# VectorE reads constant and biased columns from a PSUM bank instead of SBUF

### What does this kernel compute?

```python
e = item_emb[uv_adjacency]            # 4096 x 64 rows out of 100000
r = rating_emb[ratings]               # 5 different rows
p = user_emb[nodes]
x = relu(concatenate([e, r], -1) @ w1 + b1)
x = relu(x @ w2 + b2)
pb = broadcast_to(p[:, None, :], x.shape)
a = relu(concatenate([x, pb], -1) @ wa1 + ba1)
a = relu(a @ wa2 + ba2)
logits = (a @ wa3 + ba3)[..., 0]
attn = softmax(logits, axis=-1)
return einsum('nk,nkd->nd', attn, x)
```

### Which lines change?

In `ps_m`, one bank of PSUM, columns 129 and 130 to 133 now hold copies of the constants `C_RATING` and `C_ROW`, written once in the setup. The one-hot compare and the mask of the sums read these copies. `user_split` adds the bias in place in PSUM, and `user_s` and `user_st` are made from the biased columns there; the tile `user_x` is gone. The multiply for `user_s` becomes a `tensor_scalar`. Since TensorE writes other columns of the same bank, it has three more waits on the one-hot's semaphore, and on VectorE the mask, the reciprocal and `user_split` come ahead of the one-hot in their round. The one-hots stay in rounds 2, 6, 10 and 14.

```diff
-R_ONEHOT = 2
+R_ONEHOTS = (2, 6, 10, 14)
...
-        user_x = sb("user_x", [P, 2, D])
...
-        ps_den = ps_m[:, P:P + 1]
+        ps_den, ps_rating = ps_m[:, P:P + 1], ps_m[:, P + 1:P + 2]
+        ps_row = ps_m[:, P + 2:P + 2 + QT]
...
+            step(nc.vector.tensor_copy(ps_rating, cst[:, C_RATING:C_RATING + 1]))
+            step(nc.vector.tensor_copy(ps_row, cst[:, C_ROW:C_ROW + QT]))
...
                 nc.vector.tensor_tensor(
                     onehot[:, q % 2, :], rate_raw[:, q, :],
-                    cst[:, C_RATING:C_RATING + 1].broadcast_to([P, TILE]), ALU.is_equal
+                    ps_rating.broadcast_to([P, TILE]), ALU.is_equal
                 ).then_inc(s_onehot, 1)
...
                 nc.vector.tensor_tensor(
-                    user_x[:], ps_uw.rearrange("p (h d) -> p h d", h=2),
+                    ps_uw.rearrange("p (h d) -> p h d", h=2),
+                    ps_uw.rearrange("p (h d) -> p h d", h=2),
                     ba1_all[:].rearrange("p (a d) -> p a d", a=1).broadcast_to([P, 2, D]), ALU.add
                 ).then_inc(s_ux, 1)
                 dve.wait_ge(s_ux, g + 1)
-                nc.vector.tensor_tensor(
-                    user_s[:].rearrange("p h d -> p (h d)"),
-                    user_x[:].rearrange("p h d -> p (h d)"),
-                    cst[:, C_SGN + 1:C_SGN + 2].broadcast_to([P, 2 * D]), ALU.mult
-                ).then_inc(s_us, 1)
+                nc.vector.tensor_scalar(user_s[:].rearrange("p h d -> p (h d)"), ps_uw,
+                                        cst[:, C_SGN + 1:C_SGN + 2], None, ALU.mult
+                                        ).then_inc(s_us, 1)
...
                 nc.vector.scalar_tensor_tensor(
-                    user_st[:, half, :], user_x[:, half, :], cst[:, C_LO + 1:C_LO + 2],
-                    user_s[:, half, :], ALU.mult, ALU.add).then_inc(s_ust, 1)
+                    user_st[:, half, :], ps_uw[:, D * half:D * half + D],
+                    cst[:, C_LO + 1:C_LO + 2], user_s[:, half, :], ALU.mult, ALU.add
+                ).then_inc(s_ust, 1)
...
-                                cst[:, C_ROW:C_ROW + QT].rearrange("p (b q a) -> p b q a", a=1, b=1)
-                                .broadcast_to(shape), ALU.mult).then_inc(s_den_w, 1)
+                                ps_row.rearrange("p (b q a) -> p b q a", a=1, b=1)
+                                .broadcast_to(shape), ALU.mult).then_inc(s_den_w, 1)
...
                         pe.wait_ge(s_sum, done(g, r, LAG_SUM + 1))
                         if group_live(g, 0):
+                            pe.wait_ge(s_onehot, g * GQ + 4)
                             pe.wait_ge(s_utc, g + 1)
...
                         pe.wait_ge(s_den_w, g)
+                        if group_live(g, 0):
+                            pe.wait_ge(s_onehot, g * GQ + 3)
...
                         pe.wait_ge(s_ux, g + 1)
+                        pe.wait_ge(s_onehot, g * GQ + 4)
                         transpose_user(g + 1)
```

More of the change, by code:

```diff
@@ L565, in item_offsets, with make_onehot @@
                                         ).then_inc(s_x_off, 1)
-            def make_onehot(g, q, more):
+            def make_onehot(g, q):
                 dve.wait_ge(s_rate, (g + 1) * 16 * QT)
@@ L598, in _ @@
             user_join(0, 1)
-            make_onehot(0, 0, True)
+            make_onehot(0, 0)
             def group(g, rounds):
@@ L639, in group @@
                                                        ).then_inc(s_a1_lo, 1)
-                    if r % QT == R_ONEHOT:
-                        q = (r // QT + 1) % GQ
+                    if group_live(g, 1):
+                        if r == R_DEN_W:
+                            dve.wait_ge(s_den, g * GQ)
+                            shape = [P, GQ, QT, NPT]
+                            nc.vector.tensor_tensor(
+                                den_w[:], den[:].rearrange("p k (a n) -> p k a n", a=1).broadcast_to(shape),
+                                ps_row.rearrange("p (b q a) -> p b q a", a=1, b=1)
+                                .broadcast_to(shape), ALU.mult).then_inc(s_den_w, 1)
+                        if r == R_RDEN:
+                            dve.wait_ge(s_den_t, g)
+                            if group_live(g, 2):
+                                dve.wait_ge(s_out_c, g - 1)
+                            nc.vector.reciprocal(rden[:], ps_den).then_inc(s_rden, 1)
+                    if r == R_PX and has_next:
+                        user_split(g + 1)
+                    if r in R_ONEHOTS:
+                        q = (R_ONEHOTS.index(r) + 1) % GQ
                         if q and group_live(g, 0):
-                            make_onehot(g, q, True)
+                            make_onehot(g, q)
                         if not q and has_next:
-                            make_onehot(g + 1, q, True)
+                            make_onehot(g + 1, q)
                     if r == R_HALF0 and group_live(g, 0) and group_live(g, -2):
@@ L655, in group @@
                         item_offsets(g + 1)
-                    if r == R_PX and has_next:
-                        user_split(g + 1)
                     if r == R_USER0 and has_next:
```

### What does the profiler show before the change?

One profiled execution on the slowest core, in us unless ns is written; L12 is line 12 of the kernel. 1 busy time (PEld: TensorE's weight loads), 2 busy tenths in 40 slices (PEclk: granted clock), 3 DMA queues, 4 the chain that ended last, 5 costly groups with the idle time before them and its releaser, 6 DMA issues. The chain is left out here.

```text
span 2576.1 us, 50705 instructions
## 1 busy us (share of the span) xinstructions
PE 2430.4 (94%) x9987; PEld 1503.4 (58%) x9987; DVE 2097.9 (81%) x3634; ACT 1437.8 (56%) x2402; POOL 1918.2 (74%) x2022
## 2 busy tenths in 40 slices
PE   5999999999999999999999999999999999999997
PEld 3656566565665555656566565656565665565664
DVE  4878788787888878878788787888887888787887
ACT  2655565555555555555565555655555555555554
POOL 7777777777777777777777777777777777777772
PEclk9999999999999999999999999999999999999998
DMA  3222222222222222222222222222222222222220
GB/s 97 61 61 62 61 56 61 61 61 60 56 61 61 60 60 62 56 60 61 60 61 58 59 61 60 60 62 56 60 62 59 61 57 61 61 61 60 61 57 24
DMA packets 116803, 154.48 MB, mean 60 GB/s; under 512 B 65831, under 2 KB 79086, under 8 KB 116494
## 3 DMA queue, kind: packets, MB, share of 16 engines
q0 software_dynamic: 64576, 132.38, 19.6%
q1 hardware_dynamic: 46094, 18.96, 4.1%
q10 hardware_dynamic: 5952, 1.54, 0.3%
HBM read 150.60 MB, written 2.10 MB: 59 GB/s over the span
## 5 line engine op out<-in xcount | busy, mean ns | idle before, releaser
L401 POOL DMA_INDIRECT gathered<-in_item_emb,idx x2017 | 1916.9, 950 | 615.6 <-issue 604.9
L637 DVE SCALAR_TENSOR_TENSOR a_lo<-ps_a,a_hi 128x512 fp32r<-128x512 f32 x512 | 351.4, 686 | 279.5 <-ACT a_hi L486 277.1
L474 ACT ACTIVATE x_hi<-ps_l 128x512 fp32r<-128x512 f32 x512 | 303.9, 594 | 489.1 <-PE ps_l L790 487.2
L788 PE MATMUL ps_l<-e,w_f 128*128 128x512 f32 x1024 | 543.9, 614 | 10.0 <-DVE x_lo L622 7.4
L820 PE MATMUL ps_a<-x,wa_f 128*128 128x512 f32 x1024 | 523.4, 592 | 2.1 <-DVE a_lo L637 2.1
L480 ACT ACTIVATE x<-ps_l,b_col 128x512 f32<-128x512 f32 x512 | 350.7, 685 | 235.4 <-PE ps_l L714 225.6
L606 DVE COPY e<-ps_t 128x512 f32<-128x512 f32 x512 | 349.5, 683 | 85.4 <-PE ps_t L771 83.3
L790 PE MATMUL ps_l<-onehot,rating_st 128*128 128x512 f32 x512 | 414.6, 810 | 0.0
L622 DVE SCALAR_TENSOR_TENSOR x_lo<-ps_l,x_hi 128x512 fp32r<-128x512 f32 x512 | 350.8, 685 | 76.6 <-ACT x_hi L474 75.3
L822 PE MATMUL ps_a<-ind,user_st 128*128 128x512 f32 x512 | 408.2, 797 | 0.0
L771 PE MATMUL ps_t<-cst,gathered 128*128 128x128 f32 x2017 | 314.5, 278 | 95.8 <-DMA gathered<-in_item_emb,idx 92.4
(11 more groups left out here) (66 smaller groups left out, 2565.3 us busy)
## 6 DMA issues: line engine op xcount, KB each, us to landing
user_rows<-in_user_emb SPq DMA_DIRECT2D x3968, 0.5 KB
gathered_x<-in_item_emb ACTq DMA_DIRECT2D x2976, 0.5 KB
gathered<-in_item_emb,idx POOLq DMA_INDIRECT x2017
gathered_x<-in_item_emb SPq DMA_DIRECT2D x992, 0.5 KB
rate_raw<-in_ratings SPq DMA_DIRECT2D x128, 80.0 KB
idx<-in_edge_idx SPq DMA_DIRECT2D x128, 8.0 KB
x<-in_node_of_edge SPq DMA_DIRECT2D x1, 2048.0 KB, 13.6
out_rows_dram<-out_rows SPq DMA_DIRECT2D x32, 64.0 KB
```

Source lines behind the costliest of these rows:

```text
L401: return nc.gpsimd.indirect_dma_start(out=dst, out_offset=None, in_=table, in_offset=bass.IndirectOffsetOnAxis(ap=index, axis=0))
L637: nc.vector.scalar_tensor_tensor(a1_lo[:, k, :], ps_a1[:], 0.0, a1_hi[:, k, :], ALU.max, ALU.subtract).then_inc(s_a1_lo, 1)
L788: nc.tensor.matmul(ps_l1[:], w1_f[:, 0, :], e[:, t % 2, :], start=True, stop=False)
```

### How long did it take before?

| | |
|---|---|
| time, median of 3 runs | 2575.14 us (2574.53 to 2577.07) |
| the profiled execution: time, span | 2577.94 us, 2576.1 us |
| TensorE matmul busy | 2430.4 us, 94% |
| VectorE busy | 2097.9 us, 81% |
| ScalarE busy | 1437.8 us, 56% |
| GpSimd busy | 1918.2 us, 74% |
| item gathers, L401 | 2017 with the user gather, mean 950 ns; idle before them 615.6 us, of it 604.9 us "issue" |
| one-hot, L570 | 128, mean 682 ns |
| user_x, L578; user_s, L583 | 32 each, mean 412 and 426 ns |
| user_st, L592; den_w, L695 | 64 and 32, mean 339 and 286 ns |
| granted TensorE clock | 0.986 of full speed |

### What was expected?

The prediction took GpSimd's back-to-back gathers as the bound: 2575 us minus 11 us of lengthened gathers, with the drain unchanged at about 40 us, gives 2564 us, range 2561 to 2571.

### Faster or slower?

The kernel needs nearly the same time, 0.31% less.

The changed kernel takes 2568.18 us (median of 7 runs, 2566.59 to 2570.43) beside 2576.64 us (median of 7, 2574.53 to 2578.12) before. The ratio is 0.9969, with a 95% interval of 0.9958 to 0.9980: 8.5 us or 0.3% faster.

A forecast was written before the change was run, and what follows sets the result against it.

The forecast's parts named there:

- GpSimd sets the pace, though TensorE is busier: Whole kernel: gathers follow each other without waiting for another engine, 2016 steps of 1.2556 us; TensorE waits 84.7 us for rows.
- The long gathers come from two SBUF inputs on VectorE: In the loop: VectorE instructions with both inputs in SBUF keep GpSimd off SBUF; the change removes one input from each.
- a gather of 1.48 us: Loop gather taken as typical of the long ones, 0.54 us too much, while VectorE ran a one-hot and then user_s.
- 11 us of lengthened gathers go: Gathers' path: of about 15 us that gathers ran long, 1.7 stay in setup, perhaps 2 are other causes, 11 go.
- an undisturbed step of 1.248 us: Gather-to-gather step from 13 early steps, 4.44 to 20.66 us; 2016 of them would take some 2516 us, against 2531.21.
- The 2 us set aside for other causes: Part of the 15 us of long gathers, perhaps 2 us, that the change was expected to leave.
- The stretch after the last gather stays at about 40 us: End of the kernel: the drain after the last gather stays as it is, about 40 us.
- the 2575 that the forecast started from: Time of the kernel before, in us, from which the forecast subtracted 11 us; also the no-change outcome.
- VectorE has made the one-hot before TensorE's new waits for it: Three new waits per group normally fall after the one-hot is made; slower case: 1 us each, 96 us, ending at 2585.
- TensorE's room: TensorE's 84.7 us of waiting for gathered rows in 2200 us; would take up the new waits at no cost.

### Why was the prediction right, and where a step missed?

The main cause: a GpSimd gather that starts while VectorE runs an instruction with both inputs in SBUF is held back until about the end of that instruction, and the gathers, which follow each other without rest, set the pace of the kernel. One that began 0.08 us into a one-hot ran 0.48 us too long, one that began 0.42 us into it 0.13 us. The change takes one SBUF input from all these instructions. A pair of kernels shows it alone: with an extra instruction of one-hot size ahead of each one-hot, its constant read from PSUM, the kernel took 2568.05 us and no gather in the loop was long; with that constant read from SBUF, and all else the same, 2576.65 us, with 8.9 us of lengthened gathers.

- *GpSimd sets the pace, though TensorE is busier.* Right, except for the last group. The gathers' busy time fell by 9.9 us, the last gather started 10.0 us earlier, and the time fell by 8.5 us, while VectorE and TensorE had as much work as before. With 64 us of VectorE work added, but no operand in the gathers' way, the time did not move. But in the last 130 us of the changed kernel TensorE never waited for gathered rows again, so there the gathers are not the pace.
- *The long gathers come from two SBUF inputs on VectorE.* Right, and narrower than forecast. What counts is whether the gather's start falls inside the instruction. A one-hot that started 0.2 us into a gather did nothing; one that began 0.99 us into a gather made the next 0.30 us late, and one at 1.23 us made it 0.54 us late. The forecast called a gather of 1.48 us, 0.54 too much, a typical one; it is the longest of the loop, and the mean of the 46 long ones is 0.24 us too much. It also put that gather down to the one-hot and the `user_s` behind it; the one-hot alone does it, since a gather at 900.04 us with no `user_s` near, which began 0.08 us into its one-hot, took 1.43 us. The Trainium skill, "SBUF — State Buffer", section "Who interferes with whom", says that a VectorE instruction with two SBUF inputs contends with a GpSimd instruction that reads SBUF, and not with one that only writes it, and that the order of issue decides which of the two waits. The traces agree for the one-hots: before the change a gather was late by up to 0.54 us if it started inside one, and on time if it started first. They do not for `user_st`: three gathers that began 0.03 to 0.07 us ahead of it by the records were still 0.24 to 0.29 us late, which stays open. That it is the reading of the index list at its start that waits is inferred; no run here shows it.
- *11 us of lengthened gathers go.* Right in size, with luck in the sum. The forecast put all long gathers at 15 us, 1.7 of them in the setup and 2 of other cause. There were 13: 2.1 in the setup and 10.9 in the loop, none of them away from an instruction with two SBUF inputs. The 15 us came from an undisturbed step of 1.248 us, taken from the first 13 gathers; over the whole kernel it was 1.2491 us, some 2 us less to lose. The 2 us set aside for other causes, for which no gather was shown, happened to cancel this. Of the 10.9 us, 10.0 reached the last gather's start.
- *The stretch after the last gather stays at about 40 us.* This step missed by 2.5 us: it was 43.0 us in the profiled run and 40.4 before. The last tile's transposes came 5.89 us after the last gather's start instead of 3.25, and from there to the end it was as long as before (37.1 and 37.2 us). That is most of the distance between the forecast of 2564 us and the measured 2568.18; another 1.6 us is that the kernel before took 2576.64 us over 7 runs and not the 2575 that the forecast started from. Why the stretch grew is open: TensorE's clock was lower at the start of the last group (0.76 granted over 10 us), but so it was in a kernel with a last stretch of 40.6 us.
- *VectorE has made the one-hot before TensorE's new waits for it, and TensorE's room, the 85 us in which it waited for gathered rows, takes up the rest.* The first half missed: TensorE waited 13.0 us for it, in 20 of the 32 transposes of `out_T`. The second half held: with that wait doubled to 26.1 us the kernel took 2568.05 us, with it removed 2567.02 us.
- *Not thought of: the new order alone.* With the new order and waits but all operands in SBUF the kernel took 2582.75 us, 7.5 us slower than before. 61 of 125 one-hots then started late enough in a gather to run into the next, instead of 27. In the changed kernel the overlaps are there too (52), but they are free. Order and waits were not run apart.

### What carries over to other kernels?

Where indirect gathers from GpSimd follow each other without rest, they are the pace, however busy TensorE is; look at the spread of their durations, since a mean of 950 ns hid 46 that took up to 0.54 us too long. Then look at what VectorE runs when a gather starts: give each large instruction at most one SBUF tensor. A one-hot of one tensor input from SBUF, which ran faster (0.48 us instead of 0.68), was no way out, while reading the constant from PSUM was. Reordering VectorE moves the overlaps; here it cost 7.5 us, half of what the operands bring at that order.

### What did the runs show of the hardware?

- The contention goes both ways. A one-input one-hot from SBUF took 0.48 us by itself, and up to 0.70 us if it started between 0.49 and 0.71 us after a gather's start; a gather was up to 0.13 us late when such an instruction was still running, having started 0.35 to 0.47 us into it. In the section named above the Trainium skill states that `tensor_scalar` can enter a mode that takes both port pairs and that whoever issues first holds the shared one for the whole instruction. The traces agree that the two hold each other up, but not for a whole gather: one-hots that began 0.02 to 0.47 us into a gather took their 0.48 us and were not held.
- The two-input one-hot held back gathers only at their start and was itself hardly held: 0.67 to 0.69 us wherever it started, except within some 0.02 us of a gather's start. There it took 0.70 to 0.74 us (three before the change, two with the new order and all operands in SBUF), and the gather was on time.
- The cast of the setup, 2.29 us from SBUF to SBUF with one input, lengthened the gather that had begun 0.26 us before it from 0.94 to 2.67 us. So with this instruction, too, beginning first did not keep the gather from waiting.
